# Summing a unit's products with C half a step later on TensorE, with a fifth buffer in the ring of products

### What does this kernel compute?

```python
# x: (8, 1024, 128) float32; DI=256 channels, DS=16 states, DR=64, DC=4
def mamba(x):
    h = layernorm(x) * norm_w + norm_b
    u, z = split(h @ in_proj_w.T)                  # 256 + 256
    u = silu(causal_conv(u, conv_w, 4) + conv_b)
    dt, B, C = split(u @ x_proj_w.T, [64, 80])     # 64, 16, 16
    dt = softplus(dt @ dt_proj_w.T + dt_proj_b)
    A = -exp(A_log)
    for t in tokens:                               # the scan
        state = exp(dt[t][:, None] * A) * state + (dt[t] * u[t])[:, None] * B[t]
        y[t] = (state * C[t]).sum(-1)              # <- "sum a unit's products with C"
    return ((y + u * D) * silu(z)) @ out_proj_w.T + x

x = layernorm(x + mamba(x))
# FFN: mix 3 neighbouring tokens, 9 small MLPs (128 -> 32 -> 128), of which an argmax over
# tanh scores picks one for each token
x = layernorm(x + layernorm(x + chosen_path(mix(x))) * gamma + beta)
```

### What was edited?

`sum_states(s)` moves from the even half step `2*(s + 2)` to the odd one after it, for all units but the last one of each chunk (`s % 8 == 7`) and those of the last chunk (`s >= 32`). So the jobs of an even half step now stand ahead of the sum that they used to stand behind; those of an odd half step stand behind it as before. The ring `yc` gets a fifth buffer.

```diff
-YC_RING = 4
+YC_RING = 5
 SUM_LAG = 2
@@ TensorE's stream
             for q in range(2 * STEPS):
                 s, odd = q // 2, q % 2
-                if not odd and 0 <= s - SUM_LAG < UNITS:
+                if 0 <= s - SUM_LAG < UNITS and odd == (s - SUM_LAG < W * (NC - 1) and (s - SUM_LAG) % W < W - 1):
                     sum_states(s - SUM_LAG)
```

### What did one profiled run look like?

The page is one execution under the profiler, slowest core; times in us unless marked ns, Lnnn a source line. Parts: engine busy times, 40 slices in busy tenths (PEclk is TensorE's granted clock), DMA queues, the critical chain, the costliest instruction groups (busy, mean ns, idle before and its releaser), DMA issues. The chain is left out here.

```text
span 173.9 us, 2624 instructions; the slowest of 8 cores (169.9 to 173.9 us)
## 1 busy us (share of the span) xinstructions
PE 133.7 (77%) x786; PEld 80.5 (46%) x786; DVE 133.6 (77%) x240; ACT 128.7 (74%) x292; POOL 124.1 (71%) x101
## 2 busy tenths in 40 slices
PE   6789984869945499776099494999589799896960
PEld 2135772547543155343056360566164377553840
DVE  5156459697658989966999765899999969976673
ACT  3324797999998478998686979756697748967662
POOL 0206803869899799999999999998998976650000
PEclk9999999858978569699759755579985869999999
DMA  5700555679966799038797000445200001000101
GB/s 51 238 5 0 123 115 77 251 184 203 210 143 160 199 174 230 4 63 126 202 203 173 4 6 4 102 87 129 64 0 0 4 0 30 0 6 0 45 2 45
DMA packets 10000, 15.91 MB, mean 91 GB/s; under 512 B 2561, under 2 KB 7297, under 8 KB 9986
## 3 DMA queue, kind: packets, MB, share of 16 engines
q1 hardware_dynamic: 9986, 15.75, 40.3%
HBM read 13.15 MB, written 2.59 MB: 90 GB/s over the span
## 5 line engine op out<-in xcount | busy, mean ns | idle before, releaser
L1290 DVE TENSOR_TENSOR_SCAN st<-dec,st 128x996 f32<-128x996 f32 (+2 forms) x40 | 73.6, 1858 | 11.2 <-ACT dec L954 10.5
L1148 POOL TENSOR_TENSOR yc<-st,bc_rep 128x992 f32<-128x992 f32 (+2 forms) x39 | 69.6, 1794 | 13.6 <-DVE st L1290 13.6
L954 ACT ACTIVATE dec<-dt_rep,head 128x248 f32<-128x248 f32 (+2 forms) x156 | 59.0, 420 | 8.3 <-DVE st L1290 8.2
L1127 POOL TENSOR_TENSOR st<-du_rep,bc_rep 128x992 f32<-128x992 f32 (+2 forms) x18 | 35.4, 1968 | 0.7 <-DMA bc_rep<-bc_rows 0.7
L611 PE MATMUL by_bank<-yc,mid 128*32 128x248 f32 (+2 forms) x320 | 25.9, 406 | 2.3 <-POOL yc L1148 1.8
L1273 DVE TENSOR_TENSOR st<-du_rep,by_bank 128x992 f32<-128x992 f32 (+2 forms) x18 | 17.8, 1010 | 0.9 <-PE by_bank L595 0.9
L517 PE MATMUL bank<-ht,wcx 128*128 128x248 f32 (+1 forms) x64 | 16.0, 402 | 1.4 <-ACT zs L902 1.4
L517 PEld LDWEIGHTS bank<-ht,wcx 128*128 128x128 f32 x64 | 12.5, 220 | 5.5 <-issue 2.3
L611 PEld LDWEIGHTS by_bank<-yc,mid 128*32 128x32 f32 x320 | 7.5, 117 | 14.1 <-POOL yc L1148 6.5
L656 PE MATMUL bank<-xm,tail 128*128 128x256 f32 (+3 forms) x18 | 8.3, 582 | 2.9 <-ACT u L890 2.3
L638 PE MATMUL bank<-head,x 128*128 128x128 f32 x8 | 2.3, 348 | 10.4 <-DVE x L1318 10.3
(11 more groups left out here) (180 smaller groups left out, 246.1 us busy)
## 6 DMA issues: line engine op xcount, KB each, us to landing
dt_rep<-dt_rows SPq DMA_DIRECT2D x24, 124.0 KB, 3.7
du_rep<-du_rows SPq DMA_DIRECT2D x24, 124.0 KB, 4.4
bc_rep<-bc_rows SPq DMA_DIRECT2D x12, 186.0 KB, 4.8
tail<-in_tail SPq DMA_DIRECT2D x1, 800.0 KB, 5.4
dt_rows<-dtv SPq DMA_DIRECT2D x6, 124.0 KB, 3.6
du_rows<-duv SPq DMA_DIRECT2D x6, 124.0 KB, 2.5
bc_rep<-bc_rows SPq DMA_DIRECT2D x4, 156.0 KB, 3.4
dt_rep<-dt_rows SPq DMA_DIRECT2D x8, 62.0 KB, 2.4
```

Of the source, the lines that this page charges most:

```text
L954: last = activate(cols[:, j, 1:], times[:, j, :], ACT.Exp, scale=a_cols[:, J * k + j, n:n + 1])
L1127: tt(segments(s)[:, :, 1:], replicas(du_rep, c)[:, :, k, :], bc_of(c)[:, 0, n, :].unsqueeze(1).broadcast_to([P, J, CH[c]]), ALU.mult).then ...
L1148: tt(products_of(s), segments(s)[:, :, 1:], bc_of(c)[:, 1, n, :].unsqueeze(1).broadcast_to([P, J, CH[c]]), ALU.mult).then_inc(cmul_done, 1)
L1290: nc.vector.tensor_tensor_scan(states, dec[s % 2][:, 0:size], states, 0.0, ALU.mult, ALU.add).then_inc(scan_done, 1)
```

### How long did it take before?

| | us |
|---|---|
| median of three runs | 175.17 (173.72 to 176.52) |
| the profiled execution: span of the slowest core | 173.9 (all cores 169.9 to 173.9) |
| VectorE busy in it | 133.6 (77%) |
| TensorE matmuls busy | 133.7 (77%) |
| ScalarE busy | 128.7 (74%) |
| GpSimd busy | 124.1 (71%) |

### What was expected?

No engine alone was taken to bound the middle: VectorE waits for ScalarE, ScalarE for TensorE's strictly ordered jobs. Terms +1.5 +0.6 -0.2 made about 1.9 us, +1.4 after slack: 176.6 us, range 174.4 to 178.8.

### What happened to the run time?

Run time went up by 2.8%.

The changed kernel took 179.03 us (median of four runs, 178.78 to 179.63) against 174.44 us (the kernel before with a fourth run, 173.47 us, beside the three above): the ratio is 1.028, with a 95% interval of 1.020 to 1.035. It is slower by about 4.6 us, where 176.6 us (174.4 to 178.8) was forecast. Its profiled execution took 178.78 us in all, with a span of 177.0 us on the slowest core. The ratios here leave out runs in which one die lagged behind the other; the counts of cores further down use all runs.

The account below looks back on a forecast made before the run.

Parts of the forecast that it names:

- Sum: +1.5 +0.6 -0.2, about 1.9 us in full; some of it will be taken up by slack: Whole kernel: two delays behind transpositions, less the gain from B's projection; after VectorE's slack, +1.4 us was forecast.
- the mechanism that was named: Next chunk's first sum leaves idle time, stands behind x1's transposition and delays the packed stretch up to the hidden projection.
- the size that was forecast (+1.4): Whole kernel: net slowdown in us, after VectorE's slack takes up some of the about 1.9 us in full.
- 0.6 us had been put to the first such pass: In the chunk before, over the later transposition of hn: an estimated delay of 0.6 us in the same way.
- 1.5 us to the second: Stretch from 86.6 to 94.4 us: later hidden projection delays tanh and VectorE's decays; 1.2 to 2 us arrives, summed as +1.5.
- the gate's longer wait is covered: Gate at 93.9 us, behind the second convolution: comes later, but VectorE's 2.40 us wait for decays covers it.
- the projection of B gains 0.2 us at most: Its 0.70 us moves into idle time ahead of the gate, but VectorE is full there: 0.2 us at most.
- the fifth buffer does nothing: Ring of product buffers: a fifth one gives nothing, as nothing shown waits for the ring.
- slack takes up part of the delay: On VectorE: slack takes up some of the about 1.9 us, leaving a forecast of +1.4 us.

### Why was the prediction right in direction and wrong in size?

**The main cause, not foreseen: a lower clock on some cores.** The forecast summed delays of jobs at their durations in the old trace, and so took TensorE's clock to stay as it was. In all 10 runs of the changed kernel with a record by core, two to six cores, always in pairs of neighbours, ended with a mean granted clock under 0.80. The two profiled ones show when: the clock went from 1.00 to 0.81 right behind the convolution, at 65.4 and 65.7 us on the two cores of one and at 40.0 and 40.2 us in the other, and 0.81 stayed its ceiling to the end. In all 20 traced cores on which it fell, in this kernel and in its variants, it fell between 0.3 us ahead of a convolution's end and 1.9 us behind it. In the kernel before, 6 of 41 runs had such cores. Such cores of the changed kernel took 176.8 to 177.0 us (medians on two chips), the others in the same runs 172.3 to 172.4 us, and the time is that of the slowest core. The change had made a packed stretch there: the fourth unit's sum no longer parted the two halves of the convolution, and the fifth unit's no longer stood ahead of the projection of B. Putting only these two sums back, on one chip with the changed kernel, gave 175.64 us instead of 179.02, and no such core in 32 instead of 24 in 48: 3.4 us of its 5.5 us over the kernel before there (173.47 us). Moving only these two in the old kernel brought falls in 6 of 13 runs, where 19 runs without it had none. Why a denser stretch lowers the clock, and why in pairs, no run shows.

**The failed step.** "Sum: +1.5 +0.6 -0.2, about 1.9 us in full; some of it will be taken up by slack": this is what the later sum costs behind the transposition of x1 in two passes, less what the projection of B gains, and so a sum over TensorE's order alone. It holds for that part: on one chip, the cores whose clock did not fall went from 170.8 to 172.3 us, and the kernel with those two sums put back, which had no falls, is 1.1 to 1.4% over before (175.84 and 175.64 us on two chips, 2.0 and 2.2 us). The missing term is the clock's, which the sum puts at nothing: 3.4 us.

**Where the order costs.** Start of VectorE's gates after the core's first scan, in us, means over the profiled cores whose clock did not fall (read from their timelines), with the last column the end of the span:

| kernel | chunk 1, 2nd gate | chunk 2, 1st | chunk 2, 2nd | chunk 3, 2nd | chunk 4, 2nd | end |
|---|---|---|---|---|---|---|
| before (8 cores) | 53.0 | 69.5 | 85.8 | 113.9 | 132.6 | 148.6 |
| changed (6) | 53.9 | 71.4 | 86.4 | 114.5 | 134.0 | 149.9 |
| changed, each chunk's first unit early (4) | 52.8 | 69.2 | 85.0 | 113.3 | 132.7 | 148.6 |
| changed, the cores at 0.81 (2) | 53.7 | 71.6 | 87.5 | 115.6 | 136.8 | 154.1 |

(Chunks are counted from 0.) The sum that now stands behind the transposition of x1 costs 1.3 us at the end: the second and third row differ by 1.1 us already at chunk 1's second gate, 1.4 at chunk 2's, and no more after it. So the mechanism that was named is there, with about the size that was forecast (+1.4). That the size fits is partly luck, as its two terms are exchanged: 0.6 us had been put to the first such pass and 1.5 us to the second. In the first, hn's transposition (L512) came 0.84 us later and VectorE's wait for the decays grew by as much. In the second, the hidden projection came only about 0.3 us later: the sum stood in front at the granted clock of 0.50, 4.3 us of the stretch ran at that level instead of 5.1 (means over the cores), and the mixing took 2.46 us on average instead of 2.90.

**What else was said.** That the gate's longer wait is covered: the gate waited 3.4 to 6.4 us instead of 1.5 to 2.9, by core, and with the fourth unit back at its place the cores whose clock did not fall were no faster (172.7 us). That the projection of B gains 0.2 us at most, from a row of 0.70 us: that row is the last chunk's, of 124 tokens, and one of 248 tokens took 1.10 us; no gain is seen, as with only the fourth and fifth unit's sums later such cores had 170.8 us against 170.9. That the fifth buffer does nothing: alone 174.10 us, ratio 0.999; without it the changed kernel stayed at 179.69 us. That slack takes up part of the delay: VectorE's wait for the decays behind the second pass, 1.9 us on average before (0.36 to 2.41 by core), shrank to 0.6 us (0.32 to 0.96).

**How the lower clock costs 4.2 us on a core.** The second and the fourth row differ by 1.1 us up to chunk 3's second gate, and by a further 3.1 us in the last 38 us. There TensorE has the larger part of the chain of work that ended last. The chain covers the last quarter or so of the span; its shares of the span, in the kernel before and on core 4 of the changed one:

```profile
PE 10%; DVE 10%; ACT 4%; issue 3%; DVEq 0%
```

```profile
PE 17%; DVE 8%; issue 2%; ACT 1%; DVEq 0%
```

And its work takes longer there: between 150 and 160 us, 66 matmuls kept TensorE busy for 9.37 us on core 4 at 0.81, and 67 for 8.27 us on core 7 at 1.00. The same four matmuls of line L629 on core 4 and on core 7 (least, median and longest time in ns):

```profile
L629 PE MATMUL by_bank<-tail,zs x4: 308/308/421, 156.6 to 160.5; 128*128 128x128 f32 x4
```

```profile
L629 PE MATMUL by_bank<-tail,zs x4: 275/275/377, 153.3 to 157.1; 128*128 128x128 f32 x4
```

**The level of 0.81.** The Trainium skill, "TensorE: Matmul & The Clock Gate", Part 1, "Seeing it yourself", tells of a peak-current limit that takes TensorE to 13/16 (81.2%) when three cores of a die run dense matmuls. The level agrees with this case's 0.81; that it is the same limit is not shown. The page says that the whole die falls; here cores 4 and 5 stood at 0.81 while cores 6 and 7 of the same die kept 1.00, so the measurement decides: neighbours fall in pairs. By that rule all four cores of a die would be at 0.81 in the dense stretches of these kernels; in the traces, 28 of the 48 cores of the six profiled executions with a fall kept 1.00 as their highest level to the end.

**Left open.** Which part of the stretch matters, the convolution in one piece or the projection of B ahead of the fifth sum: with the fourth unit alone put back, low cores remained in 3 of 4 runs, which tells against the first alone, but the kernel before had them in 5 of 13 on that chip. And why these two moves alone gave low cores in 6 of 13 runs, the full change in all: the chips differed.

### What carries over to other kernels?

Look at the span and granted clock of each core before the slowest core's page: two neighbours at 0.77 beside six at 0.84 say that the loss is one of clock and not of the path, and it then shows in parts of the program that the change did not touch. When jobs are reordered on TensorE, ask what lighter jobs stood in a dense stretch (here one sum of 0.6 us between two halves of a convolution and one ahead of the projection of B; which of them counts is open); taking them away can cost the whole rest of the execution on some cores. A job that is moved out of idle time and behind the job that ends it runs there at half clock (2.1 us instead of 1.2); what of that arrives has to be followed at each such place and on more than one core: here 0.84 us at one place on every core, and at the next about 0.3 us on average, from nothing on one core to nearly 1 us on another.

### What did the hardware show that was not expected?

- A granted clock of 0.81 as a ceiling: once reached it stayed to the end, also past stretches in which TensorE idled for 5 us and the clock went to 0.50. The clock came back up to 0.81, never to 1.00.
- It came to pairs of neighbours (0 and 1, 2 and 3, 4 and 5, 6 and 7) at nearly the same moment: in the changed kernel's profile at 65.4 us on core 4 and 65.7 us on core 5, each on its own time axis.
- It depends on the chip or its condition: the kernel before had 14 low cores of 104 on one, none of 152 on another, 2 of 72 on a third.
- At a granted clock of 0.50, a job put in front of others is partly paid back: with the sum of 2.1 us in front of it, the mixing took 2.46 us on average (2.02 to 2.93) where it had taken 2.90 (2.72 to 2.93), as more of it ran at 1.00.
